# Full attention: both value steps of a key tile in one block behind the second head's score products

## The diff under test

Before, the 16 value products of a key tile ran in two blocks: the eight of query columns 0 to 511 behind the second head (j=1) and the eight of columns 512 to 1023 behind the fourth (j=3). Now both blocks run one after the other behind the second head, and nothing but score products stands behind the fourth. The number of products and of waits for exponentials does not change, nor does any other engine's program.

```diff
-                if j % 2 == 1 and r == 0 and m:
-                    if j == 1:
-                        pe.wait_ge(prob_ready, STEPS * u + 2)
-                    values(pe, u - 1, NT - 1, j // 2)
-                if j % 2 == 1 and r >= 1:
-                    if r == 1 and j == 1:
+                if j == 1 and (r or m):
+                    pe.wait_ge(prob_ready, STEPS * u + G * sum(wide[:r]) + 2)
+                    if r == 1:
                         pe.wait_ge(o_kept, 2 * u + 2)
-                    if j == 1:
-                        pe.wait_ge(prob_ready, STEPS * u + G * sum(wide[:r]) + 2)
-                    values(pe, u, r - 1, j // 2)
+                    for part in range(2):
+                        values(pe, *((u, r - 1) if r else (u - 1, NT - 1)), part)
```

## The program it belongs to

```python
B, S, d = X.shape                       # 4, 1024, 128
q = (h @ wq).reshape(B, S, N_HEADS, D_HEAD)     # 16 heads of 8
k = (h @ wk).reshape(B, S, N_HEADS, D_HEAD)
v = (h @ wv).reshape(B, S, N_HEADS, D_HEAD)
scores = jnp.einsum('bshd,bthd->bhst', q, k) * scale
attn = jax.nn.softmax(scores, axis=-1)
ctx = jnp.einsum('bhst,bthd->bshd', attn, v).reshape(B, S, d)
X = X + ctx @ wo
```

## Baseline

| | |
|---|---|
| Time, median of 3 runs | 2133.74 us (2132.89 to 2138.93) |
| Profiled execution | 2134.61 us, span 2132.7 us |
| TensorE matmul busy | 1741.6 us, 82% |
| VectorE busy | 1354.0 us, 63% |
| ScalarE busy | 1162.7 us, 55% |
| 1060 to 1740 us: TensorE, VectorE, ScalarE busy | 660.4, 552.1, 503.0 us of 680 |
| 1060 to 1740 us: granted clock of TensorE | 1.00 |
| 1740 to 1800 us: TensorE busy, granted clock | 47.65 us of 60, 1.00 |

### One profiled run, no edit

The page is one execution under the profiler, slowest core; times in us unless marked ns, Lnnn a source line. Parts: engine busy times, 40 slices in busy tenths (PEclk is TensorE's granted clock), DMA queues, the critical chain, the costliest instruction groups (busy, mean ns, idle before and its releaser), DMA issues. The chain is left out here.

```text
span 2132.7 us, 32901 instructions
## 1 busy us (share of the span) xinstructions
PE 1741.6 (82%) x10776; PEld 790.8 (37%) x10776; DVE 1354.0 (63%) x3015; ACT 1162.7 (55%) x2094; POOL 618.6 (29%) x707
## 2 busy tenths in 40 slices
PE   6799999996539983637999999999999996669990
PEld 4233333333528981322222222222222221646880
DVE  4888888761462324739887888888887860454554
ACT  4266665562424545452577777777777775332334
POOL 5033444343473553452000000000000001272662
PEclk9699999997668995856799999999999998769995
DMA  4445544423012223006011111111111100211224
GB/s 127 120 91 112 106 104 105 102 51 89 32 49 67 70 61 79 1 0 186 1 24 28 30 27 35 38 31 27 27 27 28 30 4 7 83 51 37 86 79 126
DMA packets 135330, 126.61 MB, mean 59 GB/s; under 512 B 28193, under 2 KB 117841, under 8 KB 130577
## 3 DMA queue, kind: packets, MB, share of 16 engines
q1 hardware_dynamic: 126096, 106.02, 20.8%
q0 software_dynamic: 9088, 18.70, 2.6%
HBM read 71.71 MB, written 50.84 MB: 57 GB/s over the span
## 5 line engine op out<-in xcount | busy, mean ns | idle before, releaser
L678 DVE TENSOR_REDUCE att_negmax<-att_one 128x1 f32<-128x1024 f32 x512 | 603.1, 1219 | 128.3 <-PE att_one L505 128.1
L505 PE MATMUL att_st<-in_q,in_k 96*128 96x512 bf16 x1024 | 393.8, 388 | 12.8 <-ACT att_prob L633 4.9
L505 PE MATMUL att_one<-in_k,in_q 96*128 96x512 bf16 x1024 | 362.5, 400 | 22.9 <-DVE att_negmax L678 14.1
L633 ACT ACTIVATE HT<-att_st 128x512 f32<-128x512 f32 x512 | 279.6, 597 | 152.3 <-PE att_st L505 152.3
L633 ACT ACTIVATE att_prob<-att_st 128x512 f32<-128x512 f32 x512 | 277.9, 596 | 94.6 <-PE att_st L505 94.6
L721 POOL TENSOR_TENSOR OT<-OT,att_recip 128x1024 f32 x16 | 37.6, 2352 | 792.4 <-DMA att_recip<-rsum 792.4
L505 PEld LDWEIGHTS att_st<-in_q,in_k 96*128 96x128 bf16 x1024 | 97.8, 97 | 430.5 <-ACT att_prob L633 189.0
L1024 DVE CUSTOM_DVE_ANT_0 att_junk<-att_one,band 128x387 bf16<-128x387 f32 (+1 forms) x448 | 227.0, 539 | 39.3 <-PE att_one L841 37.0
L977 ACT ACTIVATE att_prob<-att_st 128x774 f32<-128x774 f32 (+1 forms) x224 | 175.0, 787 | 123.4 <-PE att_st L866 122.5
L1664 POOL DMA_INDIRECT sent<-moe_ys,dis_target x156 | 156.5, 1003 | 156.8 <-ACT moe_ys L1784 128.9
L841 PE MATMUL att_one<-in_k,in_q 96*128 96x387 bf16 (+1 forms) x448 | 154.0, 346 | 20.6 <-DVE att_tops L1024 17.9
(11 more groups left out here) (316 smaller groups left out, 2277.0 us busy)
## 6 DMA issues: line engine op xcount, KB each, us to landing
slots<-blank SPq DMA_DIRECT2D x64, 258.0 KB, 5.0
moe_xs<-slots SPq DMA_DIRECT2D x78, 129.0 KB, 2.2
in_q<-parts SPq DMA_DIRECT2D x48, 193.5 KB
in_k<-parts SPq DMA_DIRECT2D x48, 193.5 KB
in_q<-parts SPq DMA_DIRECT2D x48, 192.0 KB
in_k<-parts SPq DMA_DIRECT2D x48, 192.0 KB
OT<-sent SPq DMA_DIRECT2D x16, 512.0 KB, 7.3
parts<-OT SPq DMA_DIRECT2D x24, 258.0 KB, 4.8
```

The lines of the kernel that those rows point to most:

```text
L505: last = pe.matmul(dst[:, c:c + n], left[:, j, r * P:(r + 1) * P], right[:, j, t0:t0 + n], start=True, stop=not masks, skip_group_check=True)
L633: act.activation(prob[r % 2][:, j, c0:c0 + n], st[:, step % 2, 0:n], ACT.Exp, scale=SCALE).then_inc(prob_ready, 1)
L678: dve.tensor_reduce(negmax[buf][:, k:k + 1], one[k % 2][:, 0:width(r)], AX.X, ALU.max, negate=True).then_inc(one_free, 1)
```

## A guess before measuring

TensorE's program order was taken to set the pace, with VectorE's reductions binding after the change. A loss of 0.65 us on each of 127 blocks gave 83 us more, predicted as 2216 us, range 2172 to 2240.

## On the chip

Slower: a run takes 4.1% more time than it did.

The changed kernel took 2222.72 us (2213.6 to 2225.2), beside 2136.34 us for the kernel before, four runs of each: a ratio of 1.0406, with a 95% interval of 1.038 to 1.0432. It is slower by 86 us. The profiled execution took 2223.92 us, span 2222.1 us.

The account below looks back on a forecast made before the run.

Parts of the forecast that it names:

- The wait before the fourth filling of a buffer for the row maxima: In each key tile, TensorE stands still before the fourth `one` tile until two reductions of 1.18 us end, at 3.43 us.
- The size of a tile: One key tile in full attention, from block end to block end, was to take 6.4 to 6.45 us against 5.73.
- the saved entry of 0.1 us: Merging two value blocks saves one entry into the f32 products, 0.32 us against 0.22 normally: 0.1 us per tile.
- The loss of 0.65 us per tile: Added time per key tile in full attention, multiplied by 127 blocks, all on the path, to give 83 us.
- ScalarE's chain: Exponentials and value block alone, per key tile: 0.43 + 6 x 0.54 + 0.36 + 1.95 = 5.98 us, so reductions bind.
- the low end: Whole kernel if only ScalarE's chain binds: a loss of 32 us, 2166 us, said to set the range's low end.
- The clock should hold: TensorE's clock was to stay at 1.00, as where it was 79% busy, from 1740 to 1800 us.
- The opposite case: Reductions keep up with two buffers and only the entry counts: 13 us saved, 2121 us; chance of faster 0.03.

## Looking back

### Why the prediction was right, and where it missed

**The cause.** Full attention runs in 16 units of eight key tiles, and in each key tile TensorE makes score products for ScalarE's exponentials, score products for VectorE's row maxima, and 16 value products. The change leaves the work as it was, but an ordinary key tile takes 6.29 us in place of 5.73, because the score products for the row maxima go through two buffers. VectorE empties one in about 1.15 us. While TensorE spends 1.84 us on 16 value products in a row, VectorE gets nothing new; after the block TensorE must fill these buffers four times, and stands still before the fourth until two reductions have ended, 3.48 us after the block's end. The score products that feed ScalarE stand behind that wait in TensorE's program, and so does the next value block. Before, a block of 0.98 us every two heads left time for the reductions. Three measurements show it: moving a single half product behind the score product that it held up cut the key tile from 6.29 to 6.08 us and the kernel from a ratio of 1.0406 to 1.0273; halving the reductions cut it to 5.89 us, and the kernel to 1.0044, while the kernel before kept 5.73 us per tile with the same cut; and halving the exponentials left it at 6.29 us. With the whole block behind the fourth head in place of the second it was 6.29 us too, so the block's length and not its place costs the time.

The prediction that the kernel would be slower by about 82 us, 2216 us, was right: it took 2222.72 us. Step by step:

- *The wait before the fourth filling of a buffer for the row maxima*: its end was forecast at 3.43 us after the block's end plus 0.1 for the signal, and came at 3.48 us. The step held. By the Trainium skill, page "TensorE: Matmul & The Clock Gate", section "Step-by-step: what each phase is for", only weight loads are pulled ahead and matmuls stay in program order. The trace agrees: the score product whose bank was free before 1213.2 us started at 1213.66, right behind the half product that waited until 1213.43.
- *The size of a tile* was forecast at 6.40 to 6.45 us and measured at 6.29. The term that was too large is above all the value block: I doubled 0.98 us to 1.95, but sixteen products in a row took 1.84 us; the saved entry of 0.1 us stood in the prediction's words and was left out of its sum. The wait with its signal, 3.53 us by forecast, gives the other 0.05. The loss of 0.65 us per tile that was multiplied is itself a little less than 6.40 to 6.45 against 5.73 gives. A unit lost 52.35 - 48.02 = 4.33 us at full clock, so 15 units lost 65 us, where the 120 blocks in them stood in the sum with 120 x 0.65 = 78 us.
- *ScalarE's chain*, forecast at 5.98 us per tile if alone, gives 5.89 us once the reductions are halved, with the same too long block in the forecast. It is a second limit close under the first, as the trace reads; no run shortened both. The time for this case, 2166 us, was called the low end and lay below the range given, which began at 2172. With half reductions in both kernels the change still costs 30.6 us over 15 units (733.0 against 702.4). So VectorE's two buffers are not all that stands in the way.
- *The clock should hold*: this step failed. In 8 of the 13 units from the third on TensorE fell to half clock for some 3 us behind the transposition of the row maxima, a product that comes once per unit. There the value block that used to stand behind it was gone: TensorE waited 0.49 us ahead of the transposition, as before, and now also 0.53 us soon behind it. Such a unit took 54.0 us and not 52.35. With the block split again in the one key tile per unit that has the transposition, the 15 units took 23.3 us less, 6.5 of them for the tile itself, and the clock held from the second unit on. That the missing block is the cause is likely, but not fully shown: with the block back the clock still fell once in 14 units when the whole block stood behind the fourth head, and without it the clock held in 12 units in a row when one half product was moved. I had argued from a window of 60 us in which TensorE was 79% busy at full clock; a mean over 60 us says nothing of two waits of half a microsecond within 2 us. In the last unit, too, the mean clock is 0.88 in the changed kernel against 1.00 before, and this unit is 7.0 us longer.
- So the total came close in part by luck, because misses met: 13 us too much for the tiles of 15 units against some 14 us left out, most of them for the clock. The last unit lost 7.0 us where its seven blocks stood in the sum with 4.6, and 3.4 us between the two profiles lie ahead of full attention and have nothing to do with the change.
- *The opposite case*, in which two buffers suffice and 13 us are saved, did not occur. The saved entry is real (1.84 us for what took 2 x 0.98), but it is smaller than the wait that comes with it: a key tile lost 0.56 us.

### What to carry to other kernels

Merging two blocks on an in-order engine saves one entry (here 0.1 us) and doubles the stretch in which its helpers get no work; lay out one period with the number of buffers and ask when each helper's buffer is free again, since a load that fits as an average (VectorE was busy 552 of 680 us in full attention before) may not fit within the period. Put products that may have to wait for a buffer behind those that are ready: here one half product moved by one place gave back 0.21 us per tile. And where a long block was what covered a chain of short dependent steps, look at the granted clock in stretches of a few us around them, not in the mean of the stage.

### What the hardware showed that I had not expected

- The clock fell in a stage whose mean was 0.98, with TensorE busy for 614 of 680 us. In the fall looked at closely TensorE had started four products in the 1.9 us before, the transposition among them; the products behind ran at 0.43 us apart in place of 0.22. By the Trainium skill, page "TensorE: Matmul & The Clock Gate", section "What's actually happening", the clock gate is seen at two levels only, 1.2 and 2.4 GHz, and the window over which activity is judged runs free of the kernel. The trace agrees with both: the spacing goes from 0.22 to 0.43 us, and the same program stretch, with the same starts up to the fall, fell in 8 of 13 units, 1.17 to 2.16 us after the transposition had started, and held in the other 5.
- With one half product moved by one place a unit took 51.10 us in place of 52.35, and the clock fell in no unit from the fourth on, although the products around the transposition started at the same distances from it, to 0.02 us, as in the units of the changed kernel in which the clock held. Which units are hit may thus change with the period of the loop, and an edit elsewhere in the loop may move a kernel by some 10 us in this way. No run separated the length of the period from the other effects of that edit, so this stays a reading and not a result.
